# A fused RWKV-6 and mixture-of-experts layer on one core: set-up and fill written in another order, the expert's bias row sent ahead of the subtraction

## The chip, the core and the metric

One core of a Trainium2 chip runs the whole program. Its engines are TensorE (PE), VectorE (DVE), ScalarE (ACT), GpSimd (POOL) and SyncE (SP, which here only issues DMAs). Each runs its own list of instructions in the order in which they were written, and they wait for each other by semaphores. The metric is the device time in microseconds (us); lower is better.

## What is computed

The input x has 8 sequences of 1024 tokens with 128 channels, fp32. Two residual blocks follow each other; `ln` is a layer norm without weights.

```python
x = x + ln(rwkv(ln(x)))     # 16 heads of 8 channels
x = x + ln(moe(ln(x)))      # shared expert + 2 of 8 experts, 128 -> 512 -> 128

# rwkv: r, k, v, g from x mixed with the token before it; per head a decay w and a bonus u
yc = (rc @ kc) * Wmat @ vc + rc @ state * wb          # Wmat: powers of w below the diagonal, u on it
state = ws * state + (kc * wk) @ vc
y = groupnorm(y) * ln_w + ln_b;  out = (y * gelu(xg @ Wg.T)) @ Wo.T

# moe: softmax over 8 logits, the top two weighted by their share
shared = gelu(x @ Wfc_s + bfc_s) @ Wproj_s + bproj_s
routed += gate[:, e] * (gelu(x @ Wfc[e] + bfc[e]) @ Wproj[e] + bproj[e])
```

## The kernel before

The tokens are cut into 16 tiles of 512 (4 chunks of 128 rows). Time is counted in **slots** z. Tables of numbers at the top (`Z_STATS` to `Z_SCAT`, lines 59 to 63) give each stage of a tile the slot in which it stands: stage s of tile t stands in slot s + 16 t. Each engine has one loop `for z in SLOTS`, and in it a fixed list of tests says what it issues in that slot, so a new tile enters every 16 slots and some four tiles are under way. A slot has no length; an engine goes on to the next one when its own instructions are issued, and only semaphores hold it.

A tile's first half (names of the trace in brackets): statistics (`ast`, `amv`), `a_rstd` on POOL (`ave`, `ars`), `nmr` on DVE (`anm`), `a_xn` on ACT (`xn`, `xha`), `a_xl` on DVE, two transposing DMAs on SP (`xta`, L407), projections on PE with the mixed weights `wa_hi` and `wa_lo`, whose results ACT copies to `rkv`. POOL forms `kend` and `rpow` (`a_kr`, L562) and eight outer products `kv` (`a_kv`, L576), PE multiplies them with the decay matrix `toep`, DVE multiplies with r and sums (`prod`, `y`; L905 to L915). Then group norm on DVE (`g_chain`, L926 to L948), transpose, ACT's `zT`, DVE's `zz`, the output weights, the residual.

The second half normalises again (`xn2`, `xhl`), routes on DVE (`route`, `place`), and POOL scatters the rows of each expert to memory with eight indirect DMAs (L600, `rows` from `xhl`). Tiles form six groups of 2, 3, 4, 4, 2 and 1. When a group is scattered, DVE's `blocks` makes a table of its blocks, and PE runs units of four blocks of 128 rows each (`X`), loaded by SP with transposes (`xX`, L431) and stored by SP (`rows` from `yw`, L443). `S` units are the shared expert. Later POOL gathers each tile's rows back (L617, `yg`), DVE combines, ACT squares, POOL takes the root (`frs`), DVE writes `ob`, SP stores it (L454). Slots of units, gathers and outputs are worked out from the same table (`schedule`, and the loop over `SCAT_AT` to `OUT_AT`). `ZTAIL` is the slot from which gathers are packed closely.

Expert weights are prepared in the fill, nine sets one after another (`PREP0`, `PREP_STEP`): SP loads (`w_load`: first layer to `w_fc`, its last row to all partitions, second layer), POOL subtracts the last row from all 128 rows (`w_sub`, L546), SP then overwrites row 127 with the bias (`w_bias`, L385, which waits for `w_sub`), ACT copies and scales (`w_fc_hi`, twice 128x512; `w_proj`), POOL forms the low part (`w_low`, L551). `zeros` is written to the row buffers by SP (`fill`, L391).

Ahead of the loops stands the set-up: SP's small loads and seven loads of x (L460), PE's transposes of the weights, ACT's copies of them (`pcol`, `wst`, `wo_t`) behind 16 exponentials for `toep` (L788), DVE's centring of the weights and the block on the projection biases `bprow` (L1133 to L1139).

Of the kernel before, what the change touches and what calls it, by code (L numbers as in the profile page):

```python
# [8 lines left out]
ALU = mybir.AluOpType  # L9
# [4 lines left out]
H, N = 16, 8  # L14
# [4 lines left out]
E = 8  # L19
# [134 lines left out]
def build(nc, x, maa_k, maa_v, maa_r, maa_g, decay, faaaa, wr, wk, wv, wg, wo, ln_w, ln_b,  # L154
          wfc_s, bfc_s, wproj_s, bproj_s, w_router, wfc, bfc, wproj, bproj, out):
    ctx = ExitStack()
    with ctx:
# [49 lines left out]
        kv = [sb(f"kv{i}", [P, TOK]) for i in range(3)]  # L207
# [44 lines left out]
        def one_row(name, n, dt=F32):  # L252
# [35 lines left out]
            "wmix wa_ev late_t late_ev late_lo r_sub br_zero br_n br_hi "  # L288
# [57 lines left out]
        def _(sp):  # L346
# [11 lines left out]
            sp.dma_start(xd[:, 0, Q:2 * Q, :], xv[:, 0, Q:2 * Q, :]).then_inc(s["x_in1"], 16)  # L358
            sp.dma_start(wrt[:, :], w_router).then_inc(s["rest_in"], 16)
# [130 lines left out]
        def _(pool):  # L490
# [40 lines left out]
            pool.wait_ge(s["rest_in"], 16 * 2)  # L531
            pool.tensor_tensor(wrt[:, :], wrt[:, :], wrtb[:, :], ALU.subtract).then_inc(s["r_sub"], 1)
# [37 lines left out]
            def a_kv(t, p):  # L570
# [3 lines left out]
                past(pool, "a_toep", n - 2)  # L574
# [913 lines left out]
```

## Time and profile before

| | us |
|---|---|
| three runs | 903.91, 909.98, 909.76 (median 909.76) |
| profiled execution | 905.93, span 904.2 |
| PE busy | 741.6 (82%) |
| DVE busy | 583.2 (64%) |
| POOL busy | 531.1 (59%) |
| ACT busy | 432.9 (48%) |
| mean granted TensorE clock | 0.941 |

A row of the timeline is: start in us, length in us, engine, line, operation, what it writes <- what it reads, sizes, how many such instructions were merged; in brackets how long the engine stood idle before it and what ended that. "SPq" are issues on SP's queue. A long DVE instruction can be one that was held up while it was already counted as running.

### The profile page before, as it was taken

The page shows a single profiled execution, that of the slowest core. Times are in us where ns is not written, and L with a number is a line of the kernel's source. Part 1 is how long each engine was busy: PE and PEld are TensorE (multiplying, and loading weights), DVE is VectorE, ACT ScalarE, POOL GpSimd, SP SyncE. Part 2 cuts the span into 40 slices and gives each one's busy share as a digit, 9 for nine tenths or more (in the row PEclk, how much of TensorE's full clock was granted, in tenths as well). Part 3 has the DMA queues.
Part 4 walks back from the last instruction along what each step waited for, and adds up shares of the span by engine and source line. Part 5 has one row for each costly group of instructions (what it writes and reads, how often), then busy time and mean ns, then how long its engine had stood idle before and what let it go on. Part 6 is the DMA issues. An engine that isn't in the chain of part 4 may idle for free.

```text
span 904.2 us, 20902 instructions
## 1 busy us (share of the span) xinstructions
PE 741.6 (82%) x6172; PEld 606.6 (67%) x6172; DVE 583.2 (64%) x1782; ACT 432.9 (48%) x1063; POOL 531.1 (59%) x594
## 2 busy tenths in 40 slices
PE   1375675779998999979899999899999999978830
PEld 1143363549787886859697888787878888867720
DVE  2486897888777696959787678678886331102221
ACT  3545656255555455454555545554554544433410
POOL 4266466456555558585465666766557475174653
PEclk9989798879999999989999999999999999999975
DMA  6634445144552437262523535353335454354631
GB/s 188 187 96 159 109 134 180 30 151 130 162 148 84 147 98 207 67 191 74 156 70 108 137 95 130 74 132 91 96 90 146 139 141 107 92 130 103 157 109 44
DMA packets 168638, 110.56 MB, mean 122 GB/s; under 512 B 95939, under 2 KB 140107, under 8 KB 168534
## 3 DMA queue, kind: packets, MB, share of 16 engines
q1 hardware_dynamic: 160342, 92.43, 35.6%
q0 software_dynamic: 8192, 16.79, 7.0%
q8 instruction: 59, 0.97, 0.5%
q14 instruction: 45, 0.37, 0.1%
HBM read 24.22 MB, written 65.01 MB: 99 GB/s over the span
## 4 chain that ended last, share of the span: by engine, by line
PE 55%; DVE 16%; issue 8%; SPq 7%; POOL 5%; ACT 4%; DMA 3%; POOLq 0%; DVEq 0%; ACTq 0%
PE bank L1225 54%; POOL yg L617 3%; SPq L431 3%; DVE prod L905 2%; DVE y L915 2%; DMA yg<-in_L_ffn_bfc 2%; SPq L443 1%; DMA xX<-rows 1%; POOL rows L600 1%; DVE y L948 1%; DVE gsq L937 1%; ACT ob L751 1%; DVE y L914 1%; PE bank L1274 1%; DVE acum L1012 1%
## 5 line engine op out<-in xcount | busy, mean ns | idle before, releaser
L1225 PE MATMUL bank<-wexp,hid 128*128 (+1 forms) x1920 | 262.5, 280 | 1.8 <-ACT yw L744 1.1
L1225 PEld LDWEIGHTS bank<-wexp,hid 128*128 128x128 f32 x1920 | 242.9, 193 | 12.7 <-issue 4.1
L738 ACT ACTIVATE hid<-bank 128x512 f32<-128x512 f32 x240 | 141.2, 595 | 188.9 <-PE bank L1225 184.4
L1225 PE MATMUL bank<-kv,toep 128*128 128x256 f32 x512 | 145.4, 411 | 27.6 <-DVE prod L905 15.3
L1225 PE MATMUL bank<-xX,wexp 128*128 128x128 f16 x2112 | 153.1, 221 | 11.1 <-DMA xX<-rows 9.4
L617 POOL DMA_INDIRECT yg<-rows,slots x128 | 124.7, 975 | 44.5 <-issue 36.4
L600 POOL DMA_INDIRECT rows<-xhl,slots x128 | 126.7, 990 | 37.0 <-issue 36.1
L1225 PEld LDWEIGHTS bank<-xX,wexp 128*128 x2112 | 127.0, 98 | 24.2 <-issue 13.5
L576 POOL TENSOR_TENSOR kv<-rkv 128x512 f32<-128x512 f32 x128 | 135.3, 1073 | 12.4 <-PE bank L1225 12.4
L1225 PEld LDWEIGHTS bank<-kv,toep 128*128 128x128 f32 x512 | 93.9, 202 | 45.9 <-issue 27.9
L905 DVE TENSOR_TENSOR prod<-bank,rkv 128x512 f32<-128x512 f32 x128 | 87.0, 680 | 9.0 <-PE bank L1225 6.9
L914 DVE TENSOR_REDUCE y<-prod 128x32 f32<-128x256 f32 x128 | 79.1, 618 | 5.8 <-DVE prod L905 0.5
L915 DVE TENSOR_REDUCE y<-prod 128x32 f32<-128x256 f32 x128 | 77.7, 607 | 0.0
L1096 DVE SCALAR_TENSOR_TENSOR acc<-yg,gk,acc 128x128 f32<-128x128 f32 x128 | 35.0, 345 | 57.7 <-DMA acc<-shared 38.8
L1225 PE MATMUL bank<-xTt,wexp 128*128 128x512 f16 x192 | 54.9, 396 | 18.0 <-ACT hid L738 12.5
L1225 PE MATMUL bank<-wa_lo,xta 128*128 128x384 f16 x128 | 44.8, 350 | 30.2 <-DMA xta<-xha 21.8
L1225 PE MATMUL bank<-wa_hi,xta 128*128 128x384 f16 x256 | 67.2, 347 | 0.0
L1104 DVE SCALAR_TENSOR_TENSOR ob<-acc,frs,xres 128x128 f32<-128x128 f32 x64 | 18.2, 346 | 70.3 <-POOL frs L538 70.3
L661 ACT ACTIVATE rkv<-bank 128x384 f32<-128x384 f32 x64 | 30.9, 488 | 54.5 <-PE bank L1225 54.3
L744 ACT ACTIVATE yw<-bank 128x512 f32<-128x512 f32 x60 | 35.8, 597 | 39.2 <-PE bank L1225 38.7
L536 POOL TENSOR_SCALAR ave<-amv 128x4 f32<-128x4 f32 x16 | 3.1, 192 | 76.3 <-DVE amv L864 76.0
L926 DVE TENSOR_REDUCE v<-sq 128x64 f32<-128x512 f32 x16 | 11.0, 686 | 47.3 <-ACT sq L702 43.5
(184 smaller groups left out, 1085.9 us busy)
## 6 DMA issues: line engine op xcount, KB each, us to landing
rows<-zeros SPq DMA_DIRECT2D x140, 256.0 KB, 3.6
rows<-yw SPq DMA_DIRECT2D x176, 64.0 KB
shared<-yw SPq DMA_DIRECT2D x16, 256.0 KB
acc<-shared SPq DMA_DIRECT2D x16, 256.0 KB
out<-ob SPq DMA_DIRECT2D x16, 256.0 KB
xres<-in_L_attn_x SPq DMA_DIRECT2D x7, 512.0 KB, 7.3
xX<-rows SPq DMA_TRANSPOSE x176
yg<-in_L_ffn_Wfc SPq DMA_DIRECT2D x8, 256.0 KB, 2.6
```

The lines of the kernel that those rows point to most:

```text
L431: sp.dma_start_transpose(dst[:, b], rows_of[g][bass.ds(blocks_at[k][b], P), :].bitcast(F16))\
L576: pool.tensor_tensor(kv[n % 3][:, :].rearrange("p (f n m) -> p f n m", n=N, m=N), k.unsqueeze(3).to_broadcast([P, 2 * Q, N, N]), v.unsquee ...
L600: pool.indirect_dma_start(out=rows_of[g].bitcast(F16), out_offset=bass.IndirectOffsetOnAxis(ap=slots[:, 2 * Q * u + i:2 * Q * u + i + 1], ...
L617: pool.indirect_dma_start(out=yg[u % 2][:, P * i:P * (i + 1)], out_offset=None, in_=rows_of[g], in_offset=bass.IndirectOffsetOnAxis(ap=slo ...
L661: return act.activation(o, i, ACT.Copy, scale=scale)
L738: act.activation(hid[:, n % 2, j, :], bkF[j % 2][:, :], ACT.Gelu_apprx_tanh, scale=FC_DESCALE)\
L744: act.activation(yw[n % 2][:, :], bkP[:, :], ACT.Copy, scale=PROJ_DESCALE).then_inc(s["y_ev"], 1)
L905: dve.tensor_tensor(prod[n % 2][:, :].rearrange("p (f n m) -> p f n m", n=N, m=N), bkT[n % 2][:, :].rearrange("p (f n m) -> p f n m", n=N, ...
L914: dve.tensor_reduce(y4[:, 2 * p], p5[:, 0], AX.X, ALU.add)
L915: dve.tensor_reduce(y4[:, 2 * p + 1], p5[:, 1], AX.X, ALU.add).then_inc(s["a_red"], 1)
L1096: dve.scalar_tensor_tensor(out=a, in0=yg[u % 2][:, (Q * k + q) * P:(Q * k + q + 1) * P], scalar=gk[:, 2 * Q * u + Q * k + q:2 * Q * u + Q ...
L1225: return pe.matmul(o, lhsT, rhs, start=start, stop=stop, **k)
```

## The change

- **Slots.** Statistics, `rstd`, `nmr`, `xn`, `xl`, `xT` of a tile come earlier (statistics by 7 slots). `xl2` goes one slot later and to the front of DVE's list, `blocks` two slots later than `place`, scatters, zero fills and first loads of a group 1 to 2 slots earlier. With `Z_SCAT` the bound `ZTAIL` moves, so the gathers of tiles 7 and 9 to 14 stand 5 to 10 slots earlier; units stand where they stood.
- **`kv`.** Five buffers instead of three; the eight products stand in slots 14, 14, 15, 15, 16, 17, 18, 19 instead of 14 to 21.
- **Expert weights.** A set every 8 slots from slot 10, instead of every 6 from slot 4. POOL subtracts in rows 0 to 126. SP sends the bias row to row 127 four slots ahead of the subtraction, waiting for the three loads instead of the subtraction. ACT takes `w_proj` before `w_fc_hi`.
- **Set-up.** As the rows of the order below show; x is loaded in the loop, sequence b in slot 32 b - 20.

```diff
-Z_STATS, Z_RSTD, Z_NMR, Z_XN, Z_XL, Z_XT, Z_EDGE, Z_PRJ, Z_G = 0, 1, 2, 3, 4, 5, 7, 8, 12
+Z_STATS, Z_RSTD, Z_NMR, Z_XN, Z_XL, Z_XT, Z_EDGE, Z_PRJ, Z_G = -7, -4, 0, 1, 3, 4, 6, 8, 12
+Z_KV = (14, 14, 15, 15, 16, 17, 18, 19)
-Z_SCAT = 54
-PREP0, PREP_STEP = 4, 6
+Z_BLOCKS, Z_SCAT = 49, 52
+PREP0, PREP_STEP = 10, 8
...
             def w_bias(i):
-                sp.wait_ge(s["w_sub"], i + 1)
+                sp.wait_ge(s[f"w_in{i % 2}"], 48 * (i // 2 + 1))
...
-            w_load(0)
-            w_load(1)
-            for b in range(1, B):
-                sp.dma_start(xd[:, b, :, :], xv[:, b, :, :]).then_inc(s[f"x_in{b + 1}"], 16)
             for z in SLOTS:
+                for b in range(1, B):
+                    if z == 32 * b - 20:
+                        sp.dma_start(xd[:, b, :, :], xv[:, b, :, :]).then_inc(s[f"x_in{b + 1}"], 16)
...
-                    if z == PREP0 + PREP_STEP * i + 1:
+                    if z == PREP0 + PREP_STEP * i - 4:
                         w_bias(i)
-                    if z == PREP0 + PREP_STEP * i + 5 and i + 2 < EXP:
+                    if z == PREP0 + PREP_STEP * i + 8 and i + 2 < EXP:
                         w_load(i + 2)
...
-                pool.tensor_tensor(w_fc[i % 2], w_fc[i % 2], w_last[i % 2][:, :], ALU.subtract).then_inc(s["w_sub"], 1)
+                pool.tensor_tensor(w_fc[i % 2][0:P - 1, :], w_fc[i % 2][0:P - 1, :], w_last[i % 2][0:P - 1, :],
+                                   ALU.subtract).then_inc(s["w_sub"], 1)
...
-                past(pool, "a_toep", n - 2)
+                past(pool, "a_toep", n - KB + 1)
...
             def w_fc_hi(i):
+                act.wait_ge(s["w_sub"], i + 1)
                 act.wait_ge(s[f"w_row{i % 2}"], 16 * (i // 2 + 1))
...
                 if z == Z_XN:
+                    decays(range(HP // 2))
                     act.wait_ge(s["wmix"], 2)
                     copy(wa_hi[:, :, :, :], wm, W_SCALE).then_inc(s["wa_ev"], 1)
+                    decays(range(HP // 2, H))
...
                     if z == PREP0 + PREP_STEP * i + 1:
+                        w_proj(i)
+                    if z == PREP0 + PREP_STEP * i + 3:
                         w_fc_hi(i)
-                    if z == PREP0 + PREP_STEP * i + 3:
-                        w_proj(i)
```

The first place is DVE in the set-up, from the statistics of tile 0 (`ast`, `amv`) on; `hid` holds the raw weights here, `xX` the projection biases. Before:

```order
L859 BN_STATS ast<-xres 128x6 x4
L864 BN_AGGR amv<-ast 128x2 x4
L1119 TENSOR_REDUCE hid<-hid 128x16
L1121 SCALAR_TENSOR_TENSOR hid<-hid 128x128
L1126 TENSOR_TENSOR hid<-hid,pcol 128x512
L1129 TENSOR_TENSOR hid<-hid 128x512
L1133 TENSOR_REDUCE hid<-xX 64x9
...
L868 SCALAR_TENSOR_TENSOR anm<-amv,ars 128x4
L874 SCALAR_TENSOR_TENSOR xha<-xn,xha 128x512
L1163 SCALAR_TENSOR_TENSOR wa_lo<-hid,wa_hi 128x1024
L1166 SCALAR_TENSOR_TENSOR wexp<-xX,wexp 32x9x128
L1170 SCALAR_TENSOR_TENSOR toep<-ident,lwb,toep 128x128 x16
```

Now:

```order
L1134 SCALAR_TENSOR_TENSOR hid<-hid 128x128
L881 SCALAR_TENSOR_TENSOR anm<-amv,ars 128x4
L1140 TENSOR_TENSOR hid<-hid,pcol 128x512
L1143 TENSOR_TENSOR hid<-hid 128x512
L887 SCALAR_TENSOR_TENSOR xha<-xn,xha 128x512
L1163 SCALAR_TENSOR_TENSOR wa_lo<-hid,wa_hi 128x1024
L1167 SCALAR_TENSOR_TENSOR toep<-ident,lwb,toep 128x128 x16
L1171 TENSOR_REDUCE hid<-xX 64x9
L1173 SCALAR_TENSOR_TENSOR xX<-hid,xX 64x1152
...
L872 BN_STATS ast<-xres 128x6 x4
L877 BN_AGGR amv<-ast 128x2 x4
```

`anm`, `xha` and `wa_lo` went ahead of the bias block and of `toep`, and the statistics of tile 1, which stood behind `toep` and `kvm`, now close the set-up.

The second place is ACT in the set-up (`toep` are the exponentials, `hid` the four weights, `rkv` the first projections' results). Before:

```order
L786 ACTIVATE wend<-lwb,hid 128x16
L788 ACTIVATE toep<-hid,lwb 128x128 x16
L661 ACTIVATE pcol<-bank 128x6
L661 ACTIVATE hid<-bank 128x128 x4
L661 ACTIVATE wo_t<-bank 128x128
L661 ACTIVATE wrt_hi<-wrt 128x8
L667 ACTIVATE xn<-xres,anm,ars 128x128 x4
```

Now:

```order
L669 ACTIVATE pcol<-bank 128x6
L669 ACTIVATE hid<-bank 128x128 x4
L669 ACTIVATE lwb<-bank 128x32
...
L675 ACTIVATE xn<-xres,anm,ars 128x128 x4
L669 ACTIVATE xha<-xn 128x512
L803 ACTIVATE toep<-hid,lwb 128x128 x4
L669 ACTIVATE wa_hi<-hid 128x1024
L803 ACTIVATE toep<-hid,lwb 128x128 x12
L669 ACTIVATE wo_t<-bank 128x128
L669 ACTIVATE rkv<-bank 128x48x8 x4
```

The copies of the weights went ahead of everything, and the exponentials behind `xn` and around `wa_hi`.

The third place is POOL from the scatters of tile 0 to the `kv` of tile 3. Before:

```order
L600 DMA rows<-xhl,slots 9216x256 x8
L562 TENSOR_TENSOR kend<-rkv,wend 128x16x4x8
L562 TENSOR_TENSOR rpow<-rkv,wpow 128x16x4x8
L576 TENSOR_TENSOR kv<-rkv 128x512 x3
L536 TENSOR_SCALAR ave<-amv 128x4
L538 TENSOR_TENSOR ars<-ave,neghalf 128x4
L576 TENSOR_TENSOR kv<-rkv 128x512
```

Now:

```order
L603 DMA rows<-xhl,slots 9216x256 x4
L548 TENSOR_TENSOR yg<-yg,acc 127x512
L538 TENSOR_SCALAR ave<-amv 128x4
L540 TENSOR_TENSOR ars<-ave,neghalf 128x4
L565 TENSOR_TENSOR kend<-rkv,wend 128x16x4x8
L565 TENSOR_TENSOR rpow<-rkv,wpow 128x16x4x8
L579 TENSOR_TENSOR kv<-rkv 128x512 x2
L554 TENSOR_TENSOR wexp<-yg,wexp 128x512
L579 TENSOR_TENSOR kv<-rkv 128x512 x4
```

Between the scatters and `kend` there now stand an expert's subtraction and the next tile's `rstd`, and an expert's low part stands among the `kv`, of which six follow each other instead of three.

## Rows read from the trace of the kernel before

**Rows 1.** Busy time by stretch: stretch, length, busy per engine, clock, DMA share, GB/s

```profile
33.00:200.00 167.00, 110.96 (x544) 73.57 (x543) 130.32 (x352) 88.74 (x255) 97.77 (x98) 0.85 0.40 126
200.00:700.00 500.00, 473.45 (x4072) 397.29 (x4071) 390.63 (x1204) 260.02 (x576) 312.92 (x339) 0.99 0.42 120
700.00:868.00 168.00, 153.77 (x1548) 133.10 (x1546) 40.14 (x171) 69.26 (x180) 95.21 (x105) 0.98 0.48 126
```

**Rows 2.** Timeline of the set-up, all engines

```profile
8.30 0.85 DVE L859 BATCH_NORM_STATS2 ast<-xres 128x6 f32<-128x128 f32 x4
9.08 0.35 DVE L864 BATCH_NORM_AGGREGATE amv<-ast 128x2 f32<-128x6 f32 x4
...
10.71 1.04 POOL L538 TENSOR_TENSOR ars<-ave,neghalf 128x4 f32<-128x4 f32 x1
...
11.82 4.76 ACT L788 ACTIVATE toep<-hid,lwb 128x128 f32<-128x128 f32 x16
...
16.65 2.01 POOL L653 TENSOR_SCALAR_AFFINE_SELECT toep<-toep 128x2048 f32<-128x2048 f32 x1 [4.90 <-ACT toep L788]
...
21.11 1.34 DVE L1133 TENSOR_REDUCE hid<-xX 64x9 f32<-64x1152 f32 x1
...
25.79 1.65 ACT L667 ACTIVATE xn<-xres,anm,ars 128x128 f32<-128x128 f32 x4 [8.26 <-DVE anm L868]
27.47 0.63 ACT L661 ACTIVATE xha<-xn 128x512 f16<-128x512 f32 x1
28.00 1.04 ACT L661 ACTIVATE wa_hi<-hid 128x1024 f16<-128x1024 f32 x1
28.13 0.69 DVE L874 SCALAR_TENSOR_TENSOR xha<-xn,xha 128x512 f16<-128x512 f32 x1 [2.37 <-ACT xha L661]
28.85 2.61 SPq L407 DMA_TRANSPOSE xta<-xha  x2
...
29.07 1.23 DVE L1163 SCALAR_TENSOR_TENSOR wa_lo<-hid,wa_hi 128x1024 f16<-128x1024 f32 x1 [0.26 <-ACT wa_hi L661]
...
31.71 4.29 DVE L1170 SCALAR_TENSOR_TENSOR toep<-ident,lwb,toep 128x128 f32<-128x128 f32 x16
...
32.69 0.48 PE L1225 MATMUL bank<-wa_lo,xta 128*128 128x384 f16 x1 [21.79 <-DMA xta<-xha]
```

**Rows 3.** Timeline of POOL: the first product of tile 0

```profile
45.34 1.05 POOL L562 TENSOR_TENSOR kend<-rkv,wend 128x512 f32<-128x512 f32 x1
```

**Rows 4.** Timeline of ACT: copies of an expert's first layer, idle time before them

```profile
68.95 0.63 ACT L661 ACTIVATE wexp<-yg 128x512 f16<-128x512 f32 x1 [7.42 <-DMA yg<-in_L_ffn_bfc]
...
79.79 0.63 ACT L661 ACTIVATE wexp<-yg 128x512 f16<-128x512 f32 x1 [3.03 <-DMA yg<-in_L_ffn_bfc]
...
108.16 0.63 ACT L661 ACTIVATE wexp<-yg 128x512 f16<-128x512 f32 x1 [2.70 <-DMA yg<-in_L_ffn_bfc]
```

**Rows 5.** Timelines of DVE and POOL: long DVE instructions, and POOL beside the last

```profile
147.99 6.32 DVE L948 TENSOR_TENSOR y<-y,grs 128x512 f32<-128x512 f32 x1
...
189.27 5.77 DVE L937 SCALAR_TENSOR_TENSOR gsq<-grs 128x64 f32<-128x64 f32 x1
...
236.01 0.81 DVE L993 TENSOR_TENSOR dl<-top 128x4 f32<-128x4 f32 x1
...
357.42 5.52 DVE L1012 TENSOR_TENSOR acum<-acum,asum 128x8 f16<-128x8 f16 x1
...
359.81 3.11 POOL L576 TENSOR_TENSOR kv<-rkv 128x512 f32<-128x512 f32 x3
```

**Rows 6.** Timeline of SP in the set-up: loads of x

```profile
11.84 13.12 SPq L460 DMA_DIRECT2D xres<-in_L_attn_x  x7
```

**Rows 7.** DMA issues: count, KB each, median us from issue to landing

```profile
yg<-in_L_ffn_Wproj SPq DMA_DIRECT2D x8, 256.0 KB, 4.8
```

**Rows 8.** Timelines of SP and POOL at the end: last stores and last gathers

```profile
874.36 0.39 SPq L454 DMA_DIRECT2D out<-ob  x1
...
878.77 1.05 POOL L617 DMA_INDIRECT yg<-rows,slots  x1 [5.62 <-DMA rows<-yw]
```

More of the change, by code:

```diff
@@ L206, in build @@
         rkv = sb("rkv", [P, 3, TOK])
-        kv = [sb(f"kv{i}", [P, TOK]) for i in range(3)]
+        KB = 5
+        kv = [sb(f"kv{i}", [P, TOK]) for i in range(KB)]
         prod = [sb(f"prod{i}", [P, TOK]) for i in range(2)]
@@ L649, in _ @@
                     gather(u, part)
-                if z == 1:
-                    pool.wait_ge(s["toep_e"], H)
-                    pool.affine_select(out=toep[:, :, :], in_=toep[:, :, :], compare_op=ALU.is_ge, fill=0.0,
-                                       base=-1, pattern=[[0, H], [1, P]], channel_multiplier=-1)\
+                if z in (2, 3):
+                    half = slice((z - 2) * HP, (z - 1) * HP)
+                    pool.wait_ge(s["toep_e"], half.stop)
+                    pool.affine_select(out=toep[:, half, :], in_=toep[:, half, :], compare_op=ALU.is_ge, fill=0.0,
+                                       base=-1, pattern=[[0, HP], [1, P]], channel_multiplier=-1)\
                         .then_inc(s["toep_m"], 1)
+                if z == 5:
+                    pool.wait_ge(s["rest_in"], 16 * 2)
+                    pool.tensor_tensor(wrt[:, :], wrt[:, :], wrtb[:, :], ALU.subtract).then_inc(s["r_sub"], 1)
         @block.scalar
@@ L778, in _ @@
             act.activation(dexp[:, 0:1], dcol[:, 0:1], ACT.Exp).then_inc(s["set_a"], 1)
+            act.wait_ge(s["setup_t"], 1)
+            copy(pcol[:, :], bkP[:, 0:NB]).then_inc(s["setup_ev"], 1)
+            for i in (V_, R_, K_, G_):
+                act.wait_ge(s["setup_t"], 5)
+                copy(wst[:, i, :], (bkA, bkB, bkC, bkT0)[i][:, 0:C]).then_inc(s["setup_ev"], 1)
             act.wait_ge(s["set_p"], 3)
@@ L786, in _, with decays @@
             act.activation(wend[:, :], lwb[:, 0:H], ACT.Exp, scale=pidx[:, 1:2]).then_inc(s["set_a"], 1)
-            for h in range(H):
-                act.activation(toep[:, h, :], ebar, ACT.Exp, scale=lwb[:, h:h + 1]).then_inc(s["toep_e"], 1)
-            act.wait_ge(s["setup_t"], 1)
-            copy(pcol[:, :], bkP[:, 0:NB]).then_inc(s["setup_ev"], 1)
-            for i in range(4):
-                act.wait_ge(s["setup_t"], 2 + i)
-                copy(wst[:, i, :], (bkA, bkB, bkC, bkT0)[i][:, 0:C]).then_inc(s["setup_ev"], 1)
-            act.wait_ge(s["setup_t"], 6)
-            copy(wo_t[:, :], bkT1[:, 0:C]).then_inc(s["setup_ev"], 1)
-            act.wait_ge(s["r_sub"], 1)
-            copy(wrt_hi[:, :], wrt[:, :], W_SCALE).then_inc(s["late_ev"], 1)
+            def decays(heads_of):
+                for h in heads_of:
+                    act.activation(toep[:, h, :], ebar, ACT.Exp, scale=lwb[:, h:h + 1]).then_inc(s["toep_e"], 1)
             b_view = wexp[0:64, :].rearrange("p (e f) -> p e f", f=E_STEP)[:, :, BIAS:BIAS + C]
@@ L1123, in _ @@
             dve.wait_ge(s["set_d"], 4)
+            nmr(anm, amv, ars, "a_rs", "a_nmr", 0)
             dve.wait_ge(s["setup_ev"], 5)
@@ L1155, in _ @@
                 t = tile_at(z, Z_NMR)
-                if t is not None:
+                if t:
                     nmr(anm, amv, ars, "a_rs", "a_nmr", t)
@@ L1167, in _ @@
                                              op0=ALU.mult, op1=ALU.subtract).then_inc(s["late_lo"], 1)
-                    dve.wait_ge(s["toep_m"], 1)
-                    for h in range(H):
-                        dve.scalar_tensor_tensor(out=toep[:, h, :], in0=ident[:, :], scalar=lwb[:, H + h:H + h + 1],
-                                                 in1=toep[:, h, :], op0=ALU.mult, op1=ALU.add)\
-                           .then_inc(s["toep_d"], 1)
                 u = tile_at(z, Z_X1)
@@ L1190, in _ @@
                     place(u)
-                    if u in LAST:
-                        blocks(LAST.index(u))
+                u = tile_at(z, Z_BLOCKS)
+                if u in LAST:
+                    blocks(LAST.index(u))
                 t = tile_at(z, Z_KVM)
```

119 lines of the change are left out of this document (68 added, 51 removed).

## The prediction

> **What bounds the kernel now.** I read the busy time by stretch first, because the slots before the first expert unit, the middle and the tail have different limits. From 200 to 700 us PE is busy 473.45 of 500 us, and from 700 to 868 us 153.77 of 168 [rows 1]: there a microsecond is only to be had by taking it from PE, or lost by making PE wait. From 33 to 200 us PE is busy 110.96 of 167 us while DVE is busy 130.32 [rows 1]: this stretch, the fill, is a chain through ACT, DVE, POOL and SP with waits in it, and it can be shortened. Before 33 us PE does next to nothing: the first projection starts at 32.69 [rows 2].
>
> Next the set-up in order of time. ACT runs 16 exponentials for `toep` from 11.82 to 16.58 before it copies the transposed weights that DVE waits for; DVE then does the bias block from 21.11 on, ahead of the product `anm` that ACT waits for until 25.79 [rows 2]. Last the waits of ACT in the fill and the longest single DVE instructions: three stops of ACT behind the bias row's DMA [rows 4] and three DVE instructions of 5 to 6 us that normally take 0.2 to 0.7 [rows 5].
>
> The sum is made against the profiled execution's own 905.93 us (span 904.2 and 1.7 around it). That is 3.8 under the median of the three runs, 909.76; the runs spread from 903.91 to 909.98, so I take its gap to the median as scatter.
>
> **Set-up: 14.3 us earlier.** Now the weights' copies go first on ACT, `toep` is split around `wa_hi`, `anm` stands right behind the centring of V, and the bias block and `toep` go behind `xl` and `wa_lo`. Statistics of tile 0 still end at 9.43, POOL's two steps take 1.3 more (they started 0.3 before 10.71), so `anm` is there at about 11; ACT is free when `toep` began, 11.8. Then `xn` 1.65 and `xha` 0.63 end at 14.2, `xl` 0.69 at 15, and from the first transpose to the first matmul it was 32.69 - 28.85 = 3.8: PE starts at 18.8 [rows 2]. What could hide this: `wa_lo`, behind four exponentials (4.76/16 = 0.30 each) and `wa_hi` 1.04, is done at 14.2 + 1.2 + 1.04 + 1.23 = 17.7, just inside. The chain then meets DVE: the other twelve exponentials end at 20.0, POOL's second half of the mask (2.01/2) at 21.0, eight `toep` products (4.29/16 = 0.27) at 23.2, the bias block (21.11 to 25.6, say 4.5) at 27.7, the statistics of tile 1 (now ahead of tile 0's products, like those from 8.30 to 9.43) 1.2, and POOL's two steps for them 1.3: `kend` of tile 0, which stands behind those on POOL, at about 30.5 to 31 [rows 2]. It was 45.34 [rows 3]. Term: -14.3. The PE start alone would give 13.9, so the two ends agree.
>
> The loads of x move too: seven stood in a row on SP for 13.12 us [rows 6], all covered by the set-up. Now each of 1.87 stands in a steady slot, 13 slots ahead of its reader. Bounds 0 (SP has room) and 13.1 (all exposed); it is nearest to 0, since the slots ahead are worth far more than one issue. Taken: +1.
>
> **Bias rows: -8.** ACT stood 7.42, 3.03 and 2.70 us before its copy of an expert's first layer [rows 4]; the bias DMA could only be sent when POOL's subtraction was done. Now POOL leaves row 127 alone and SP sends the row four slots ahead. Not the whole 13.2 is on the path: ACT's neighbours behind it were due about 2.3 us earlier (square of y), 2.0 (zT) and 3.8 (last copies of r, k, v), by when their inputs were ready. Bounds 0 and -13.2. Next late is DVE, which already fills 78% of the stretch. The wait does not vanish for SP: it now waits for the three loads to land, median 4.8 us after issue for the slowest [rows 7], with the next transposes and fills behind it; the loads are issued four slots earlier and a slot of the fill lasts over 2 us (167 us for some 75 slots, [rows 1]), so I count nothing.
>
> **DVE behind POOL: -9 in the fill, +2 and +4 given back.** At 147.99 and 189.27 a DVE instruction with two SBUF inputs ran 6.32 and 5.77 us: it started while POOL issued the last of eight scatters (`rows` from `xhl`), and ended with the fifth of the products queued right behind (`kend`, `rpow`, three `kv`) [rows 5]. At 236.01, where POOL had waited ahead of its products, such a DVE instruction lost one product only, 0.81 us in all [rows 5]. The change puts scatters two slots earlier and the next tile's `rstd` between them and `kend`, so at these two places POOL should wait first: 5.6 + 5.5 less one product each. Bounds 0 and -11.2; taken -9.
>
> Against it, `kv` has five buffers instead of three, and five of eight `kv` stand in the first slots. A queue of 2 + 3 products becomes 2 + 5 (with an expert's low part between them in five tiles). For tile 0 the four two-input instructions ahead of the first `prod` can each lose a product of 3.11/3 = 1.04 [rows 5]: 0 to 4, taken +2. In the five tiles with an expert step in that place, 0 to 2.1 each, 0 to 10.4 in all: taken +4.
>
> **Middle: +6.** In the gather tiles POOL still goes from its last gather straight to `kend`; the DVE instruction at 357.42 took 5.52 us because of that, and POOL's three `kv` end there at 359.81 + 3.11 [rows 5]. Two more products make it 7.6. Five tiles have gathers ahead of `kend`: 0 to 10.4, taken +6, since PE is nearly full and waits for this DVE chain soon after. The Trainium skill, page "SBUF — State Buffer", section "Who interferes with whom", says that of a DVE instruction with two SBUF inputs and a GpSimd instruction that reads SBUF the second one blocks until the first has finished. By that rule a DVE instruction loses one product however long the queue is, the term is 0 and the sum 6 lower; the trace shows it at 236.01 but not at 357.42, where five passed.
>
> **Tail: +3.** Gathers of tiles 7 and 9 to 14 move up 5 to 10 slots, but the last tile's cannot: they start at 878.77, released by the last unit's stores, which on SP stood behind the output of tile 13 at 874.36 [rows 8]. Now the output of tile 14 stands ahead of them as well, so `ob` of tile 14 must be done first; on the other side no `frs` stands between the last gathers. Bounds -4 (that and the wait at 874.36 saved) and +8 (an output waited for on SP in the full stretch before, and delayed transposes); taken +3.
>
> Moving `blocks` two slots, the 127-row subtraction and the routing weights to later slots: 0 each; they fill holes of DVE and POOL, and what waits for them (PE's second `toep` slot) waits for `blocks` today too. Uncovered, `blocks` could cost PE one `prod` group, 1.8 us, at five tiles; the range has room for it.
>
> Sum: 905.9 - 14.3 + 1 - 8 - 9 + 2 + 4 + 6 + 3 = 890.6. I predict **891 us**, own range 882 to 899.
>
> **Rivals.**
> 1. *The middle stays untouched and all waits go.* Set-up -14.3, bias -8, both long DVE waits -11, tile 0 +2, the rest 0: 874.6. For it: the rows at 236.01. Against: the queue does get longer. Chance 0.18.
> 2. *DVE paces the fill.* DVE is busy 130 of 167 us there; where ACT and POOL stop waiting, DVE's own work comes next and neither -8 nor -9 arrives: 907.6. Against: the gaps are at the very places where DVE itself was stopped. Chance 0.17.
> 3. *The bias wait only moves to SP.* If SP reaches its wait before the loads land, the transposes of the next tile stand behind it and the -8 is lost: 898.6. Against: the four slots. Chance 0.05.
> 4. *Slower: the longer product queue starves DVE in more tiles.* If the waiting `rstd` does not break the queue, seven products (7.3 us) can stop DVE in further tiles of the middle, where PE then stands too. From two such tiles (14.6) nothing is left of the gain; four give 891 + 29 = 920. For it: three such stops exist. Against: in most tiles POOL waits for r, k, v just before. Chance 0.10.
>
> The forecast has 0.50.
>
> **How the numbers follow.** Within 1% of the median is 900.7 to 918.9, about what a measurement of this kernel can tell from no change. Faster: forecast 0.50, rival 1 0.18 and over half of rival 3, 0.71. Same: nearly all of rival 2, the rest of 3 and the mild part of 4, 0.21. Slower: 0.08. The range that leaves out two in ten reaches from rival 1 to rival 2: 874 to 908.
>
> **What would show it.** First projection on PE at 18 to 20 us, `kend` of tile 0 at 30 to 32. No ACT wait for the bias DMA before a first-layer copy; else rival 3 shows as SP standing ahead of it. No DVE instruction over 3 us before 180. PE dense from about 175 instead of 200. DVE instructions of about 7.5 us behind gathers in the middle are the +6; more than five of them are rival 4, none is rival 1. Last gathers about 2 us later after the last unit's stores. It is wrong if the dense stretch starts later than 190, or lasts over 10 us longer from there.

## The result, and the profile after

The changed kernel takes 930.78 us (median of four runs, 928.17 to 931.23), the kernel before 907.35 (903.91 to 909.98): 2.5% slower, ratio 1.0255 with a 95% interval of 1.0207 to 1.0302. 891 had been forecast, with 874 to 908 as the range and 0.08 for slower.

The set-up went as foreseen. The first projection starts at 18.78 us instead of 32.69 [rows 2], and `kend` of tile 0 at 31.68 instead of 45.34 [rows 3]. What became of these 13.7 us is seen in the `kend` of later tiles. These are the timelines of POOL; first the kernel before, tiles 4, 8 and 15:

```profile
189.84 1.06 POOL L562 TENSOR_TENSOR kend<-rkv,wend 128x512 f32<-128x512 f32 x1
...
357.80 1.05 POOL L562 TENSOR_TENSOR kend<-rkv,wend 128x512 f32<-128x512 f32 x1
...
655.82 1.14 POOL L562 TENSOR_TENSOR kend<-rkv,wend 128x512 f32<-128x512 f32 x1
```

and the changed kernel, tiles 0, 4, 8 and 15:

```profile
31.68 1.05 POOL L565 TENSOR_TENSOR kend<-rkv,wend 128x512 f32<-128x512 f32 x1
...
179.92 1.04 POOL L565 TENSOR_TENSOR kend<-rkv,wend 128x512 f32<-128x512 f32 x1
...
350.75 1.06 POOL L565 TENSOR_TENSOR kend<-rkv,wend 128x512 f32<-128x512 f32 x1
...
676.84 1.14 POOL L565 TENSOR_TENSOR kend<-rkv,wend 128x512 f32<-128x512 f32 x1
```

The lead is 13.7 at tile 0, 9.9 at tile 4, 7.1 at tile 8, and a delay of 21.0 at tile 15. With the spans, 904.2 and 929.0, the execution splits into four stretches, and so does the forecast:

| stretch | before | after | moved by | forecast |
|---|---|---|---|---|
| start to `kend` of tile 0 | 45.34 | 31.68 | -13.7 | -14.3 |
| tile 0 to tile 4 (fill) | 144.50 | 148.24 | +3.7 | -8 - 9 + 2 + 4 = -11 |
| tile 4 to tile 15 (middle) | 465.98 | 496.92 | +30.9 | +6 |
| tile 15 to the end | 248.38 | 252.16 | +3.8 | +3 |

The +1 for the loads of x is in no row: they stand in slots 12 to 204, over most of the execution. So the first and last stretch were right, and the two between were wrong by 14.7 and 24.9 us. The prediction's own sign of being wrong came with them: it had set a limit of 10 us for a longer dense stretch, and the middle is 30.9 us longer. The busy time by stretch of the changed kernel answers to [rows 1]:

```profile
33.00:200.00 167.00, 115.88 (x608) 81.87 (x609) 148.35 (x362) 86.36 (x252) 100.67 (x104) 0.83 0.44 132
200.00:700.00 500.00, 449.94 (x3761) 376.08 (x3760) 392.96 (x1128) 243.81 (x538) 294.74 (x317) 0.96 0.43 115
700.00:868.00 168.00, 153.29 (x1539) 132.30 (x1538) 51.52 (x212) 70.34 (x178) 96.13 (x107) 0.97 0.49 126
```

From 200 to 700 us PE was busy 473.45 us with 4072 products; now it is 449.94 with 3761. PE waits more there, and what it waits for is in the view of PE's waits (waiting group, what released it, us in all, times, longest). Before:

```profile
PE bank L1225 <- DVE tbl L1083: 8.0, 4, 2.7
```

and after:

```profile
PE bank L1241 <- DVE tbl L1096: 25.1, 4, 8.7
...
PE bank L1241 <- POOL kend L565: 12.9, 4, 7.2
...
PE bank L1241 <- DVE slots L1047: 7.8, 4, 2.4
```

The top line is the block table: four stops of 8.71, 6.23, 6.02 and 4.13 us, 17 us more than before. The line for `kend` is not new, 12.4 us before. One of the four stops in DVE's and PE's timelines, tile 6 of the changed kernel:

```profile
269.43 0.17 DVE L1047 CAST slots<-slf 128x8 int32<-128x8 f32 x1
269.51 0.69 DVE L893 TENSOR_TENSOR kvm<-bank,heads 128x512 f32<-128x512 f32 x1
270.12 1.32 DVE L967 TENSOR_TENSOR zz<-zT,gT 128x512 f32<-128x512 f32 x1
...
272.47 0.68 DVE L918 TENSOR_TENSOR prod<-bank,rkv 128x512 f32<-128x512 f32 x1
...
274.30 0.14 DVE L1071 TENSOR_SCALAR cnt_i<-bank 1x8 int32<-1x8 f32 x1
...
276.91 0.18 DVE L1096 SCALAR_TENSOR_TENSOR tbl<-exf,rof 1x32 int32<-1x32 f32 x1
```

```profile
277.24 2.05 PE L1241 MATMUL bank<-kv,toep 128*128 128x256 f32 x4 [6.23 <-DVE tbl L1096]
```

`slots` ends `place`; before the change `blocks` came next. Now `kvm`, `zz`, the state and the first `prod` with its sums stand between, 4.7 us from 269.60 to 274.30, and the table takes 2.8 more. PE's second `toep` product writes to the PSUM bank in which the totals lie that `cnt_i` reads, and the code makes it wait for the whole table.

The other new loss is on DVE. Five long instructions between 340 and 640 us, where before there were three, of 5.52 [rows 5], 4.06 and 5.52 us:

```profile
351.19 6.75 DVE L1006 TENSOR_TENSOR dl<-top 128x4 f32<-128x4 f32 x1
...
402.73 4.40 DVE L1042 TENSOR_TENSOR prp<-oh,pos 128x64 f32<-128x64 f32 x1
...
534.51 4.35 DVE L1006 TENSOR_TENSOR dl<-top 128x4 f32<-128x4 f32 x1
...
585.04 3.79 DVE L1042 TENSOR_TENSOR prp<-oh,pos 128x64 f32<-128x64 f32 x1
...
626.88 9.82 DVE L1117 SCALAR_TENSOR_TENSOR ob<-acc,frs,xres 128x128 f32<-128x128 f32 x4
```

The fourfold last line is one `ob` of 9.03 us and three of 0.34. None is left in the fill, as forecast; but there the group norm of tile 0 now lies beside POOL's products (58.51 to 66.79 us), and eight of its instructions, normally 0.23, take about 1 us each:

```profile
58.65 0.99 DVE L953 TENSOR_TENSOR gtm<-gsq,gve 128x64 f32<-128x64 f32 x1
59.67 0.97 DVE L955 SCALAR_TENSOR_TENSOR grs<-gtm,grs 128x64 f32<-128x64 f32 x1
60.67 0.99 DVE L950 SCALAR_TENSOR_TENSOR gsq<-grs 128x64 f32<-128x64 f32 x1
```

ACT's stops for the bias row are gone too; this is all that it still waits ahead of a first-layer copy, in answer to [rows 4]:

```profile
43.44 0.63 ACT L669 ACTIVATE wexp<-yg 128x512 f16<-128x512 f32 x1 [2.12 <-POOL yg L548]
...
79.70 0.63 ACT L669 ACTIVATE wexp<-yg 128x512 f16<-128x512 f32 x1 [0.95 <-POOL yg L548]
```

### The profile page after: what moved, and what is told of

It is laid out like the page before. It is cut to its first block, busy times and chain, and to the rows that moved or that the text cites. A ratio compares the mean times of both kernels' runs of the same rounds, so it can differ in the third digit from the quotient of the medians.

```text
span 929.0 us, 20913 instructions
## 1 busy us (share of the span) xinstructions
PE 755.8 (81%) x6172; PEld 618.7 (67%) x6172; DVE 619.6 (67%) x1782; ACT 432.0 (46%) x1063; POOL 531.9 (57%) x595
## 4 chain that ended last, share of the span: by engine, by line
PE 47%; DVE 24%; issue 10%; SPq 7%; POOL 6%; DMA 3%; ACT 2%; POOLq 0%; DVEq 0%; ACTq 0%
PE bank L1241 47%; POOL yg L620 5%; SPq L434 3%; DVE prod L918 2%; DVE y L928 2%; DVE ob L1117 2%; DVE dl L1006 2%; SPq L446 1%; DVE prp L1042 1%; DMA xTt<-xhl 1%; DVE zz L967 1%; DVE y L927 1%; DVE oh L1012 1%; DVE state L908 1%; DVE toep L1167 1%
## 5 line engine op out<-in xcount | busy, mean ns | idle before, releaser
L1241 PE MATMUL bank<-wexp,hid 128*128 (+1 forms) x1920 | 268.4, 284 | 4.5 <-ACT yw L752 3.9
L1241 PEld LDWEIGHTS bank<-wexp,hid 128*128 128x128 f32 x1920 | 248.8, 197 | 15.8 <-issue 7.0
L1241 PE MATMUL bank<-kv,toep 128*128 128x256 f32 x512 | 149.7, 421 | 46.4 <-DVE tbl L1096 25.1
L603 POOL DMA_INDIRECT rows<-xhl,slots x128 | 128.8, 1006 | 35.2 <-issue 35.2
L1241 PEld LDWEIGHTS bank<-kv,toep 128*128 128x128 f32 x512 | 97.0, 208 | 64.4 <-issue 38.2
L1117 DVE SCALAR_TENSOR_TENSOR ob<-acc,frs,xres 128x128 f32<-128x128 f32 x64 | 28.6, 508 | 61.2 <-POOL frs L540 61.2
L538 POOL TENSOR_SCALAR ove<-oss 128x4 f32<-128x4 f32 x16 | 3.1, 193 | 107.1 <-ACT zT L723 107.1
L1241 PE MATMUL bank<-wa_lo,xta 128*128 128x384 f16 x128 | 44.5, 348 | 12.4 <-DMA xta<-xha 7.8
L759 ACT ACTIVATE ob<-acc 128x128 f32<-128x128 f32 x64 | 18.9, 298 | 48.1 <-DVE acc L1109 47.8
```

The costliest lines, as they stand in the source:

```text
L603: pool.indirect_dma_start(out=rows_of[g].bitcast(F16), out_offset=bass.IndirectOffsetOnAxis(ap=slots[:, 2 * Q * u + i:2 * Q * u + i + 1], ...
L1117: dve.scalar_tensor_tensor(out=ob[u % 2][:, qs(q)], in0=acc[u % 2][:, qs(q)], scalar=frs[:, q:q + 1], in1=chunk_of(xres, u, q), op0=ALU.mu ...
L1241: return pe.matmul(o, lhsT, rhs, start=start, stop=stop, **k)
```

## The experiments

Twelve kernels, each timed beside the kernel before on the same chip (its median lay between 907.97 and 908.92). Theory: the place of the block table and the five buffers are two separate losses. Rival: PE is late for some other reason of the new slots, and either edit only moves the stop.

**The block table back in slot 47.**

```diff
-Z_BLOCKS, Z_SCAT = 49, 52
+Z_BLOCKS, Z_SCAT = 47, 52
```

> The changed kernel with the block table back in slot 47, right behind place. Theory: in the changed kernel the table stands on DVE behind kvm, zz, state and the first prod, and PE's second toep product waits for it because the totals lie in the same PSUM bank: PE stood 6.23, 6.02 and 4.13 us there (before: 2.29, 2.39 and under 0.84). Moved back, these three stops fall to about 2.3, 2.4 and 1, and the time falls by about 11 us, to 920. Rival: PE only trades this stop for a later one (DVE is late anyway), the time stays within 3 us of 930.8.

913.70 us, ratio 1.0068 (1.0036 to 1.0101): 17.1 less than the changed kernel. The four stops fell from 25.1 to 8.3 us in all:

```profile
PE bank L1241 <- DVE tbl L1096: 8.3, 4, 3.5
```

16.8 us of waiting taken away and 17.1 of time: the loss is shown. The expectation counted only the three stops of the middle; the one in the fill (8.71) was as much on the path.

**Three `kv` buffers, slots 14 to 21.**

```diff
-Z_KV = (14, 14, 15, 15, 16, 17, 18, 19)
+Z_KV = (14, 15, 16, 17, 18, 19, 20, 21)
...
-        KB = 5
+        KB = 3
```

> The changed kernel with three kv buffers and the eight products in slots 14 to 21, as before. Theory: seven products in a row stop DVE for longer; the five long DVE instructions between 340 and 640 us (6.75, 4.40, 4.35, 3.79 and 9.03 us) fall to about the 5.5, 0.7, 4.1, 0.7 and 5.5 of before, the many DVE instructions of 1 us beside POOL's products in the fill get fewer, and the time falls by 10 to 18 us, to 913 to 921. Rival: the queue is hidden and the loss is in the other parts; within 3 us of 930.8.

911.90 us, ratio 1.0035 (1.0015 to 1.0055): 18.9 less, a little more than the 10 to 18 expected. Buffers and slots of the products were changed together and are not told apart; "five buffers" stands for both from here on. From tile 4 to tile 15 it takes 13.9 us more than the kernel before; the changed kernel with the table moved back takes 16.9 more there, the changed kernel 30.9.

**Both.**

> Both edits together. Theory: the two losses add, 930.8 - 11 - 14 = about 906, so level with the kernel before; the set-up's 13.7 us would then still be lost to a third part (the fill paced by DVE, or the scatters and gathers in their new slots). Rival, if these two were all that is wrong with the change: 907.4 - 13.7 = about 894.

894.53 us, ratio 0.9834 (0.9782 to 0.9887). The losses add, 17.1 + 18.9 = 36.0 of 36.3, and what is left is the set-up's lead, whole, less a longer tail: the rival of this run (894) was right and the expected 906 wrong, as no third loss of weight shows. Its `kend` of tiles 0, 4 and 15:

```profile
31.59 1.04 POOL L565 TENSOR_TENSOR kend<-rkv,wend 128x512 f32<-128x512 f32 x1
...
175.14 1.04 POOL L565 TENSOR_TENSOR kend<-rkv,wend 128x512 f32<-128x512 f32 x1
...
640.86 1.13 POOL L565 TENSOR_TENSOR kend<-rkv,wend 128x512 f32<-128x512 f32 x1
```

That is a lead of 13.8, 14.7 and 15.0: the fill brings 1 us, the middle nothing.

**Five buffers alone, in the kernel before,** with the products in the slots of the change.

```diff
+Z_KV = (14, 14, 15, 15, 16, 17, 18, 19)
...
-        kv = [sb(f"kv{i}", [P, TOK]) for i in range(3)]
+        kv = [sb(f"kv{i}", [P, TOK]) for i in range(5)]
...
-                past(pool, "a_toep", n - 2)
+                past(pool, "a_toep", n - 4)
...
-                    t = tile_at(z, Z_KV + p)
+                    t = tile_at(z, Z_KV[p])
```

> The kernel before with five kv buffers and the products in slots 14, 14, 15, 15, 16, 17, 18, 19, nothing else. Theory: the longer queue alone costs 10 to 14 us here too (DVE instructions of 7.5 us instead of 5.5 at five places, each lost product 1.04 us, and more beside it): 917 to 921. Rival: the buffers are harmless or help by themselves and hurt only with the new slots: 900 to 909.

928.43 us, ratio 1.0214 (1.0150 to 1.0278), a loss of 19.5, more than the 10 to 14 expected: the same price without any other part of the change. Each of the three long stops in [rows 5] is two products longer here, as is the one at 615 us; the one of 4.06 grows by 0.34 only. Two more appear, in tiles 9 and 13 (412.55 and 587.7, 7.6 us each), where the kernel before had 0.71 at most:

```profile
153.82 8.30 DVE L949 TENSOR_TENSOR y<-y,grs 128x512 f32<-128x512 f32 x1
...
195.47 7.80 DVE L943 SCALAR_TENSOR_TENSOR grs<-gtm,grs 128x64 f32<-128x64 f32 x1
...
366.75 7.54 DVE L1013 TENSOR_TENSOR acum<-acum,asum 128x8 f16<-128x8 f16 x1
...
412.55 7.59 DVE L1013 TENSOR_TENSOR acum<-acum,asum 128x8 f16<-128x8 f16 x1
```

**The set-up alone.** From the kernel of both edits, most else back: scatters from slot 54, expert sets from slot 4 every 6, the late bias row over 128 rows, `w_fc_hi` ahead of `w_proj`. The new set-up stays, and with it the earlier slots of a tile's first steps, the loads of x in the loop and `xl2` in its new slot.

```diff
-Z_BLOCKS, Z_SCAT = 47, 52
-PREP0, PREP_STEP = 10, 8
+Z_BLOCKS, Z_SCAT = 47, 54
+PREP0, PREP_STEP = 4, 6
...
-                sp.wait_ge(s[f"w_in{i % 2}"], 48 * (i // 2 + 1))
+                sp.wait_ge(s["w_sub"], i + 1)
...
```

> The changed kernel with everything but the set-up and the early slots of a tile's first steps put back: three kv buffers in slots 14 to 21, block table in slot 47, scatters from slot 54, expert sets from slot 4 every 6, the bias row sent behind POOL's subtraction over 128 rows (x loads stay in the loop). The forecast had the set-up alone at -14.3. Theory: the set-up's lead of 13.7 us at kend of tile 0 is carried to the end, and the rest of the fill's edits bring about nothing: 893 to 897. Rival, if the bias rows and the slots of the scatters bring what was forecast for them (8 and 9 us): this kernel stays at 900 or above, or loses part of the lead in the fill.

905.30 us, ratio 0.9971 (0.9950 to 0.9992). The number is the rival's, the place is not: the lead exists and is lost, but not in the fill. `kend` of tiles 0, 4 and 15:

```profile
37.25 1.05 POOL L565 TENSOR_TENSOR kend<-rkv,wend 128x512 f32<-128x512 f32 x1
...
178.99 1.04 POOL L565 TENSOR_TENSOR kend<-rkv,wend 128x512 f32<-128x512 f32 x1
...
654.81 1.14 POOL L565 TENSOR_TENSOR kend<-rkv,wend 128x512 f32<-128x512 f32 x1
```

8.1 us ahead at tile 0 (the expert steps from slot 4 stand on POOL ahead of `kend`), 10.9 at tile 4, 1.0 at tile 15. In the tiles with gathers ahead of `kend`, PE stands for `kend`, which waits behind POOL's gathers:

```profile
349.51 1.32 PE L1241 MATMUL bank<-rkv,kend 128*128 128x128 f32 x8 [2.46 <-POOL kend L565]
...
395.05 2.05 PE L1241 MATMUL bank<-rkv,kend 128*128 128x128 f32 x8 [4.79 <-POOL kend L565]
...
569.71 2.05 PE L1241 MATMUL bank<-rkv,kend 128*128 128x128 f32 x8 [4.81 <-POOL kend L565]
```

**The set-up and the early scatters.**

```diff
-Z_BLOCKS, Z_SCAT = 47, 54
+Z_BLOCKS, Z_SCAT = 47, 52
...
-    z = 16 * LAST[g] + Z_SCAT + 5
+    z = 16 * LAST[g] + Z_SCAT + 6
```

> The kernel with the set-up alone (905.3 us: it reached tile 4 with a lead of 10.8 us and ended with 3 to 4) with scatters, zero fills, first loads and gathers in the slots of the change (52 instead of 54). Theory: the lead was lost in the tiles with gathers, where PE stood 2.46, 4.79 and 4.81 us for kend behind POOL's gathers; with the earlier slots these fall to about 2 each, the time to 895 to 899. Rival: the sets of expert weights every 8 slots instead of every 6 are what the 10 us come from; 903 or above.

897.57 us, ratio 0.9894 (0.9846 to 0.9943), 7.7 less. Two of those three stops are now 2.38 and 2.17 us, the first is under 0.6, and the middle takes 467.9 us instead of 475.8. The earlier scatters and gathers are what carries the lead through.

**The early scatters alone, in the kernel before.**

```diff
-Z_SCAT = 54
+Z_SCAT = 52
...
-    z = 16 * LAST[g] + Z_SCAT + 5
+    z = 16 * LAST[g] + Z_SCAT + 6
```

> The kernel before with scatters, zero fills, first loads and gathers in the slots of the change (52 instead of 54), nothing else. Theory: worth 5 to 8 us here as well, 900 to 904, if the earlier gathers let POOL be at kend in time. Rival: without the early rstd the indirect DMAs still stand directly ahead of kend and nothing changes: within 3 us of the kernel before.

908.05 us, ratio 1.0010 (0.9974 to 1.0045): nothing, as its rival had it. Its `kend` of tile 15 stands at 652.36, 3.5 earlier, and the tail takes 251.2 us, 2.8 longer than before; that is the tail term (+3 forecast) by itself.

**The late bias row.** The kernel of both edits with SP waiting for the subtraction again, over 128 rows, in the slot behind it; the sets stay 8 slots apart.

> The kernel of both edits (three kv buffers, block table in slot 47; 894.5 us) with the bias row sent behind POOL's subtraction over 128 rows, as before the change; all slots stay. As forecast, the early bias row is worth 8 us: 902.5. Theory now: DVE paces the fill, its idle time there is 13 us of 143.5, and ACT's wait is not on the path: within 2.5 us of 894.5, while ACT waits for the bias DMA some 15 to 25 us in all.

895.51 us, ratio 0.9861 (0.9828 to 0.9895), so 1.0 more than with the early row, less than the two can be told apart. ACT waited for the bias DMA 1.72, 2.29 and 1.95 us, less than the 15 to 25 expected, since sets 8 slots apart leave room. In the kernel of the set-up alone, sets every 6 slots, ACT stood 30.9 us for the same DMA between 31 and 175 us, and its fill (37.25 to 178.99) took 141.7 us against 143.6 of the kernel of both edits, which never waits for it: ACT's stops alone do not set the length of the fill.

**One product less.**

```diff
-        KB = 3
+        KB = 2
```

> The kernel of both edits with two kv buffers instead of three, so a queue of 2 + 2 products instead of 2 + 3. Theory: each stop of DVE behind POOL shortens by one product (5.69 to 4.65 us at 339, 383, 553 and 599 us) and the time falls by 2 to 6 us, to 888 to 892, in line with the 17 to 19 us that two more buffers cost. Rival: POOL, which may now be one product ahead only, makes PE wait for kv, and the time rises to 897 to 905.

891.09 us, ratio 0.9830 (0.9789 to 0.9870). Three stops are left, of 4.02, 4.64 and 4.73 us; 3.4 us by the medians, within the intervals.

**`rstd` between the gathers and `kend`.**

```diff
-Z_STATS, Z_RSTD, Z_NMR, Z_XN, Z_XL, Z_XT, Z_EDGE, Z_PRJ, Z_G = -7, -4, 0, 1, 3, 4, 6, 8, 12
+Z_STATS, Z_RSTD, Z_NMR, Z_XN, Z_XL, Z_XT, Z_EDGE, Z_PRJ, Z_G = -7, -3, 0, 1, 3, 4, 6, 8, 12
```

> The kernel of both edits with the next tile's rstd one slot later on POOL, so that in the five tiles with gathers its two steps stand between the last gather and kend instead of ahead of the last two gathers. Theory: a DVE instruction is held through the whole queue of products only where a POOL indirect DMA is followed directly by kend, as nowhere in the fill since rstd stands there; the five stops of 5.69, 5.67, 3.59, 5.70 and 5.68 us fall to 1 us each, and the time falls by 5 to 12 us, to 882 to 890. Rival: the stop depends on the queue of products alone, the five stay, and the time stays within 2.5 us of 894.5.

891.30 us, ratio 0.9827 (0.9794 to 0.9860). The mechanism is as expected: all five stops are gone, and between 330 and 620 us none is over 1.2. The time moved 3.2 us by the medians, under the 5 to 12 expected, and the ratios can't be told apart: in the kernel of both edits PE stood 2.86 us behind one of those stops and hardly behind the others. In DVE's timeline of tile 9 the kernel of both edits had

```profile
383.30 5.67 DVE L1033 TENSOR_SCALAR gk<-th 128x4 f32<-128x4 f32 x1
```

and this one, with POOL's two steps ahead of `kend`, has

```profile
379.74 0.28 POOL L538 TENSOR_SCALAR ave<-amv 128x4 f32<-128x4 f32 x1
380.10 1.03 POOL L540 TENSOR_TENSOR ars<-ave,neghalf 128x4 f32<-128x4 f32 x1
381.12 1.04 POOL L565 TENSOR_TENSOR kend<-rkv,wend 128x512 f32<-128x512 f32 x1
...
383.13 4.14 POOL L579 TENSOR_TENSOR kv<-rkv 128x512 f32<-128x512 f32 x4
```

```profile
384.25 1.05 DVE L1042 TENSOR_TENSOR prp<-oh,pos 128x64 f32<-128x64 f32 x1
```

**Only the read of the totals back in slot 47.** The changed kernel, five buffers and table in slot 49; `count` issues `cnt_i`, the first of the table's twelve instructions, and `blocks` the other eleven.

```diff
...
                     place(u)
+                    if u in LAST:
+                        count(LAST.index(u))
...
-                        past(pe, "t_n", NT * sum(u <= t - 2 for u in LAST))
+                        k = sum(u <= t - 2 for u in LAST)
+                        past(pe, "t_n", NT * (k - 1) + 1 if k else 0)
```

> The changed kernel (930.8 us; five kv buffers, block table in slot 49) with one edit: DVE's first instruction of the block table, the one that reads the totals from the PSUM bank, stands in slot 47 behind place, the eleven others stay in slot 49, and PE's second toep product waits for that first one alone. Theory: PE stood for the bank, not for the table, so its four stops there (8.71, 6.23, 6.02 and 4.13 us, 25.1 in all; 8.3 with the whole table in slot 47) fall below 1 us each and the time falls to 906 to 914, at or a little below the 913.7 of the whole table in slot 47. Rival: the table's own 2.6 us on DVE in slot 49 holds PE anyway through the next prod; 918 or more.

907.28 us, ratio 0.9986 (0.9957 to 1.0016): 23.5 less than the changed kernel, and 6.4 less than with the whole table in slot 47. PE's waits have no line for `tbl` any more, and for the first instruction alone

```profile
PE bank L1245 <- DVE cnt_i L1051: 0.4, 1, 0.4
```

PE needed the bank, not the table. The Trainium skill's page "PSUM — Partial Sum Buffer", section "PSUM bank collisions raise a hardware error", has the rule behind the wait: PSUM is to be guarded by the bank, also where two users touch other columns of it. The run shows its price when the guard holds for eleven instructions that don't read the bank.

**All that paid,** or seemed to by the medians. Two buffers, `rstd` behind the gathers, the totals read in slot 47.

> All that has paid so far in one kernel: two kv buffers, rstd behind the gathers, the totals read in slot 47 and the table in slot 49 with PE waiting for the first instruction alone. Theory: the kernel with the two first edits alone, 894.5, less 3 (two buffers), less 3 (rstd), less 4 to 8 for the 10.8 us that PE still stood for the table: 881 to 887. Rival: what is taken away is already hidden behind PE, 889 or above.

883.21 us, ratio 0.9724 (0.9677 to 0.9772), the fastest kernel of the case: 2.8% below the kernel before, 5.1% below the changed one.

## Why the prediction was wrong

The steps by the medians, each from one kernel to the next: 907.97 before; 897.57 with set-up and scatters; 895.51 with the sets every 8 slots; 894.53 with the early bias row; 913.70 with five buffers; 930.78 with the table in slot 49. The steps of 2.1 and 1.0 us in the middle of this row lie within the intervals.

1. **Set-up, -14.3: right.** 13.7 on the trace, and PE's first projection at 18.78 where 18.8 was forecast. At `kend` of tile 0, though, the set-up alone brings 8.1; the other 5.6 come from the expert sets that start later, since their steps on POOL stood ahead of `kend`. That the lead reaches the end was taken for granted; it does only with the earlier scatters (905.30 against 897.57), to which the forecast had given a part in the fill and none in the middle.
2. **x loads, +1.** Nothing in the runs speaks against it; not tried by itself.
3. **Bias rows, -8: wrong.** In the kernel before, ACT stood behind the bias row's DMA eight times, 29.4 us in all, of which the text had three; the change took all of them away. The time did not follow: 2.1 us with the sets 8 slots apart and 1.0 with the early row. The step that failed is that 8 of these us were free to be gained. In the fill of the kernel before, 9.7 us of the bias DMA stood on the chain of work that ended last, followed back from the end; when they were gone, work beside them was as long.
4. **DVE behind POOL in the fill, -9: wrong.** The two long stops went, by the order on POOL that the text named. The step that failed is that nothing but these two was counted: with POOL's products beside it, one small DVE instruction after another now loses up to one product, as the rows of 1 us in the group norm show. Between `kend` of tile 0 and of tile 4 DVE ran 316 instructions in both kernels; their lengths add up to 138.9 us before and 142.8 with both edits. An estimate of what DVE lost, from the lengths in the two traces (each instruction against the fastest tenth of the same line and shape, where it took over 0.15 us more): 18.5 us before in 16 instructions, 11.2 of it in the two long stops, and 22.0 with both edits in 29 instructions, none of them long. The busy time of this stretch, first before, then with both edits:

```profile
45.30:189.80 144.50, 98.36 (x482) 66.69 (x483) 118.75 (x316) 76.29 (x227) 87.70 (x91) 0.85 0.40 124
```

```profile
31.60:175.10 143.50, 97.23 (x480) 68.63 (x481) 127.37 (x316) 75.95 (x227) 90.18 (x93) 0.83 0.44 134
```

   So points 3 and 4 together brought 1 us of 17: the figure of rival 2, to which 0.17 was given. Its reason, that DVE's own work comes next, holds in part. On the chain of work that ended last DVE has 72.9 us of this stretch before and 80.4 with both edits, while ACT, SP and DMAs together fall from 30.7 to 10.6; but the work of DVE did not grow, the time it is held did. That DVE paces the fill is argued from this and not shown, as no run took work from DVE there.
5. **Longer queue, +2 + 4 + 6 = +12: the mechanism right, the size off.** It cost 19.2, and 19.5 in the kernel before. In the changed kernel nearly all of it lies in the middle, +17.2 where +6 stood. The forecast took the two more products as the price (7.6 us stops, five of them). The trace shows shorter stops (6.75, 4.40, 4.35, 3.79 and 9.03, in all 28.3 us), little more than the 26.3 with three buffers in the kernel of both edits; what changed is where they fall. In tile 9 of the kernel with the table in slot 47 `prp` was held to the last of six `kv` and `slots` was ready 8.7 us after `kend` began (399.12 and 390.38), in the kernel of both edits 6.0 after it (389.85 and 383.82). PE's second `toep` product waits for `slots`: 2.31 us in the one, not at all in the other. The busy time from `kend` of tile 4 to that of tile 15, first with both edits, then with five buffers and the table in slot 47:

```profile
175.14:640.86 465.72, 437.41 (x3707) 364.94 (x3706) 384.54 (x1113) 243.25 (x540) 296.94 (x315) 0.98 0.45 125
```

```profile
174.98:657.91 482.93, 444.41 (x3710) 369.72 (x3711) 392.42 (x1116) 247.16 (x552) 292.34 (x315) 0.96 0.45 121
```

   PE is busy 7.0 us longer with the same work, at a granted clock of 0.96 instead of 0.98, and stands 10.2 us longer: its waits for DVE's routing steps `pos`, `asg` and `slots` go from 3.1 to 13.8 us. The forecast priced the stops on DVE; what counts is how late the routing then is for PE, and what PE loses of its clock.
6. **Moving `blocks`, 0: wrong, and with 17.1 us the largest miss.** The step was that the moved instructions fill holes, since PE's second `toep` slot "waits for `blocks` today too", with 1.8 us at five tiles if uncovered. The wait was there before (2.73, 2.29, 2.39 and 0.56 us), so at these four tiles the table was already the last thing that PE waited for. What was put ahead of it, 4.7 us of `kvm`, `zz`, state and `prod` at tile 6, came on top: the four stops grew by 6.0, 3.9, 3.6 and 3.6 us.
7. **Tail, +3: right**, 3.8, and 2.8 with the early scatters alone. The way is the forecast one: counted from `kend` of tile 15 the last gathers start 5.2 us later (904.98, against 878.77 in [rows 8]), since on SP the last unit's stores stand behind the output of tile 14, sent at 900.56; from these gathers to the end it takes 1.4 us less.
8. **The other rivals.** Rival 4 named the longer queue in further tiles, 920 from four of them. The changed kernel has long stops in tiles 8, 9, 12, 13 and 14, five as forecast and not more; 9 and 13 had none before, but with the change's slots they have one with three buffers too; in the kernel before it takes the five buffers to stop them. So no more tiles were stopped than the +6 had counted, and still the queue cost more. Rival 3 had SP standing for the loads ahead of the bias row. It did, 11.4 us in four stops where nothing had been counted, but between 20 and 200 us SP still stood 48.6 us for `xha`, so it was mostly early for the transposes. The move of the table, which decided, was among no rivals.

891 less the forecast's missing parts closes the sum: +17 for the table, +7 for the queue and +16 for the bias rows and the stops in the fill make 931.

## What to carry to other kernels

An instruction that an engine already waits for has no slack: before moving it, look in the view of waits for a line that it ends, and charge all that it is put behind. Where the wait guards a PSUM bank, let it end with the last instruction that reads the bank. Count the time that an engine loses in a stretch, not its longest stops: two stops of 6 us went here, and DVE lost as much again in pieces of 1 us. Waits taken from several engines of one stretch do not add up to a gain until the chain that is left is known to be shorter.

## What had not been expected

**The order on POOL between a gather and `kend`.** The prediction read this off one row, the 5.52 us of [rows 5]; moving `rstd` shows it. One DVE instruction was held for the whole queue of products, 5.67 us and up to 9.03, where POOL went from an indirect DMA straight to `kend`; with two small steps between, the same kernel lost one product at a time, 1.05 us. Not expected was that it also hits an instruction with one SBUF input, the `gk` of 5.67 us above. The Trainium skill, page "SBUF — State Buffer", section "Who interferes with whom", says that of a DVE and a GpSimd instruction that need the ports they share the second blocks until the first has finished, and that some DVE instructions with one input can take these ports as well. The trace agrees where POOL's two steps stand between, and differs behind a gather.

**TensorE's clock.** Around the third long wait for the table and around the fourth, PE stood 2.18 and 6.02 us, and 3.00 and 4.13 us. The granted clock by stretches of 10 us of the changed kernel, columns as in [rows 1]:

```profile
450.00:460.00 10.00, 3.50 (x19) 2.83 (x20) 7.36 (x24) 2.76 (x6) 0.00 (x0) 0.60 0.30 105
460.00:470.00 10.00, 10.00 (x87) 9.66 (x87) 6.49 (x14) 2.93 (x11) 5.32 (x6) 0.89 0.11 28
...
640.00:650.00 10.00, 5.87 (x28) 5.26 (x27) 6.32 (x18) 3.95 (x15) 0.00 (x0) 0.50 0.16 52
```

From 640 to 650 it was 0.50, the lower level of 1.2 GHz, and in the full stretch behind the third stop, 460 to 470, PE still ran at 0.89. In the kernel before, the same places had 1.00. The clock is a small part of the table's price, though: from `kend` of tile 4 to that of tile 15 the changed kernel takes 14.0 us more than with the table in slot 47, and PE's busy time is 1.8 of it (446.24 against 444.41). The queue's part was 7.0 of 17.2.
